# The attention residual and the output bias summed in PSUM by TensorE

## The chip, the cores and the metric

The kernel runs on all 8 cores of one Trainium2 chip, as one launch. A core has five engines that run their own instruction queues and wait for each other by semaphores: TensorE (PE, matmuls, with its weight loads as PEld), VectorE (DVE), ScalarE (ACT), GpSimd (POOL) and SyncE (SP, which issues the loads). Matmul results land in PSUM, eight banks of 512 float32 for each of 128 partitions; everything else lives in SBUF. The metric is the device time in microseconds (us) of the slowest core. Each core computes one of four sequences in full, and half of its tokens in the last layer of experts.

## What is computed

The program is two layers. The reference of the part that matters here, cut to its core:

```python
def _forward(x, Wq, bq, Wk, bk, Wv, bv, Wo, bo, W1, b1, W2, b2, g1, be1, g2, be2, gf, bef):
    for l in range(L):                                  # L = 4, x is 512 tokens by 128 features
        q = (x @ Wq[l] + bq[l]).reshape(B, S, H, HD)    # 16 heads of 8
        ...
        att = _causal_linear_attention(_feature_map(q), _feature_map(k), v)
        x = x + att.reshape(B, S, Dm) @ Wo[l] + bo[l]
        y = x = _ln(x, g1[l], be1[l])
        y = jax.nn.gelu(y @ W1[l] + b1[l], approximate=False)
        y = y @ W2[l] + b2[l]
        x = _ln(x + y, g2[l], be2[l])
    return _ln(x, gf, bef)
```

Ahead of it stands a first block (a pooled attention and a small feed-forward step with its norms), behind it a mixture of eight experts. The line with `Wo` is the one that the change is about. All data are float32.

## The kernel before

A sequence of 512 tokens is worked on as two groups of 256 (`G = 2`, `T = 256`, two tiles of 128 tokens: `NT = 2`). A **unit** is one layer of one group: `u` from 0 to 7, with `layer(u) = u // 2` and `group(u) = u % 2`. Each engine's program is written out as a loop over `u` from 0 to 8, in which the attention of unit `u` is interleaved by hand with the feed-forward part of unit `u - 1`. No scheduler moves anything: an engine takes its instructions in the order of the source and stops at each `wait_ge`.

One pass of the loop on TensorE, in order: project keys, values and queries from `xT` (L393, L403, L399); five `keep_clock` matmuls (L329, the identity times the identity into a bank that nobody reads); transpose the keys (L318); transpose the first norm's result `z1` of unit `u - 1` (L480); the chunk states (L420); the first feed-forward matmuls (L491); the first half of the scores (L433), the denominators (L439), the second feed-forward matmuls (L501), the second half of the scores; then the attention against the earlier chunks (`attend_before`, L452) and within a chunk (`attend_within`, L462), **one `keep_clock` matmul, the transposes of the second norm's result of unit `u - 1`** (`norm2_to_features`, L510, in units 1 to 6 only) and the output projection (`output`, L471), which waits for VectorE's `attT`.

The next pass needs those transposes: ScalarE copies them, scaled and shifted, into `xT` (L786), and only then the next unit's keys can be projected.

The residual of the output projection goes like this. GpSimd keeps a tile `res[:, g]`, which holds the unit's input in token order plus the output bias: `block_residual` for the first layer (L1289) and `residual2` for the others (L1326 and L1330: second norm times `g2`, then plus `be2 + bo`). VectorE's `residual_sum1` waits for the projection and for `res`, adds the two into `y1` (L1051), and takes the statistics of `y1` (L878, L881). ScalarE makes the reciprocal root, and VectorE's `norm1` writes `z1` from `y1` (L886), two instructions of 128 by 128. The profile cuts digits off the names: `y`, `z` and `res` stand for both of a kind, `bank` for every PSUM tile.

VectorE's order in a pass: `residual_sum1(u - 1)`, the values with their bias (`v_tm`, L999), the keys' feature map (L985, L987), `norm1(u - 1)`, the queries' map (L992, L994), the running key sums (L1012), three of four masked key copies (`keys_g`, L1006), the states (L1018 to L1027), eight value copies (L285), the masked scores (L1034), the second residual and norm (L1063, L878, L886), and `attT` (L1045). GpSimd's order: `residual1(u - 1)` (L1316, L1320), the fourth key copy (L1293), the weighed key sums (L1311), eight value copies (L285), `residual2(u - 1)`.

In PSUM the attention result `o_ps` and the output projection `wo_ps` are the two halves of bank 5; the scores' halves are banks 3 and 4.

Of the kernel before, what the change touches and what calls it, by code (L numbers as in the profile page):

```python
# [13 lines left out]
G = 2  # L14
T = S // G
NT = T // 128
# [22 lines left out]
def build(nc, a, out):  # L39
# [6 lines left out]
    with ctx:  # L46
# [6 lines left out]

        ident = sb("ident", [128, 128])
        ones = sb("ones", [128, 128])
        causal = sb("causal", [128, 4, 128])
        same_g = sb("same_g", [128, 4])
        same_g_wide = sb("same_g_wide", [128, C, NC])
# [60 lines left out]
        log_den = sb("log_den", [128, T])  # L119
        inv_T = sb("inv_T", [128, T])  # L120
        attT = sb("attT", [128, T])
        y1 = sb("y1", [128, 2, NT, 128])
        z1 = sb("z1", [128, 2, NT, 128])
        x1T = sb("x1T", [128, 2, T])
        res1 = sb("res1", [128, 2, NT, 128])
# [61 lines left out]
        v_ps, den_ps = banks[2][:, 0:T], banks[0][:, T:2 * T]  # L187
        kv_ps = bank[:, 1:1 + RT, T:T + NT * C]
        s_ps = [banks[3], banks[4]]
        o_ps, wo_ps = banks[5][:, 0:T], banks[5][:, T:2 * T]  # L190
        h_ps = [banks[6 + f // 2][:, f % 2 * T:(f % 2 + 1) * T] for f in range(NF)]
        y2_ps, z1T_ps, z2T_ps = h_ps[0], h_ps[2], h_ps[1]

# [18 lines left out]
        def over_tiles(row):  # L212
# [35 lines left out]
                             "s_kp", "s_qj", "s_ktm"))  # L248
        s_kv, s_kc, s_st, s_ks, s_qk, s_p, s_ld, s_iT, s_att = (
            sem(n) for n in ("s_kv", "s_kc", "s_st", "s_ks", "s_qk", "s_p", "s_ld", "s_iT", "s_att"))  # L250
        s_y1, s_bn1, s_mv1, s_lv1, s_rs1, s_z1, s_x1T, s_h = (
            sem(n) for n in ("s_y1", "s_bn1", "s_mv1", "s_lv1", "s_rs1", "s_z1", "s_x1T", "s_h"))
        s_y2, s_bn2, s_mv2, s_lv2, s_rs2, s_z2, s_xT = (
            sem(n) for n in ("s_y2", "s_bn2", "s_mv2", "s_lv2", "s_rs2", "s_z2", "s_xT"))
        s_shift, s_r1m, s_r1, s_r2m, s_res, s_x2b = (
            sem(n) for n in ("s_shift", "s_r1m", "s_r1", "s_r2m", "s_res", "s_x2b"))

        f_c2, f_res, f_bn, f_mv, f_lv, f_rs, f_g, f_y, f_z = (
# [55 lines left out]
        def _(pe):  # L315
# [126 lines left out]
            def attend_before(u):  # L442

                pe.wait_ge(s_st, u + 1)
                if u:
                    pe.wait_ge(s_y1, u)
                first = 1 if group(u) == 0 else 0
                for n in range(first, NC):
                    for j in range(4):
                        q = slice(32 * j, 32 * j + 32)  # L450
                        before = state[q, u % 2, :, n - 1] if n else state[q, (u - 1) % 2, :, NC - 1]
                        pe.matmul(o_ps[q, n * C:(n + 1) * C], before, qT[q, u % 2, n * C:(n + 1) * C],  # L452
                                  start=(n == first), stop=False, skip_group_check=True)

            def attend_within(u):
# [7 lines left out]
                                       probs[:, u % 2, n, q], start=False, stop=True, skip_group_check=True)  # L463
                mm.then_inc(pe_o, 1)

            def output(u):
                if u == 0:
                    pe.wait_ge(ld_o, 16)
                pe.wait_ge(s_att, u + 1)
                for t in range(NT):  # L470
                    mm = pe.matmul(wo_ps[:, t * 128:(t + 1) * 128], attT[:, t * 128:(t + 1) * 128],  # L471
                                   w_o[:, layer(u), :], start=True, stop=True)
                mm.then_inc(pe_wo, 1)

            def norm1_to_features(u):
# [59 lines left out]
            def expert_up(i):  # L535
                g, e = i // E, i % E
                pe.wait_ge(a_own, g + 1)
                if i == 0:
                    pe.wait_ge(s_y1, UNITS)
                if i >= 3:  # L540
                    pe.wait_ge(a_u, i - 2)
                for f in range(NF):
                    mm = pe.matmul(u_ps[i % 3][:, f * 128:(f + 1) * 128], we_1[:, e, f * 128:(f + 1) * 128],  # L543
                                   ownT[:, g, :], start=True, stop=True)
                mm.then_inc(pe_u, 1)
# [31 lines left out]
            for u in range(UNITS + 1):  # L577
                if u < UNITS:
                    if u != 1:
                        project_keys(u)  # L580
                    project_values(u)
                    if u != 1:
                        project_queries(u)
                        keep_clock(5)
                if u == 0:
                    ffn_to_tokens(1)
                if u < UNITS:
                    keys_to_tokens(u)
                if u == 1:
                    keep_clock(8)  # L590
                if u == UNITS:
                    keep_clock(12)
                if u:
                    norm1_to_features(u - 1)
                if 1 <= u < UNITS:
                    states(u)
                if u == UNITS:
                    keep_clock(3)
                if u == 0:
                    states(u)  # L600
                    keep_clock(4, 5)
                    norm_to_features(5, 2).then_inc(p_x2, 1)
                    keep_clock(0)
                if u:
                    mlp_up(u - 1, (0, 1))
                    mlp_up(u - 1, (2, 3))
                if u < UNITS:
                    scores(u, 0)
                    denominators(u)
                if u:  # L610
                    mlp_down(u - 1, (0, 1))
                    if u == UNITS:
                        own_to_features(0)
                    mlp_down(u - 1, (2, 3))
                if u < UNITS:
                    scores(u, 1)
                    if u == 0:
                        project_keys(1)
                    attend_before(u)
                    attend_within(u)  # L620
                    if u == 0:
                        project_queries(1)
                    keep_clock(1)
                if u and u - 1 < UNITS - G:
                    norm2_to_features(u - 1)
                if u < UNITS:
                    output(u)
# [247 lines left out]
        def _(dve):  # L875
# [171 lines left out]
            def residual_sum1(u):  # L1047
                p = u % 2
                dve.wait_ge(pe_wo, u + 1)
                dve.wait_ge(s_res, u + 1)  # L1050
                dve.tensor_tensor(y1[:, p], tiles(wo_ps), res[:, group(u)], ALU.add).then_inc(s_y1, 1)  # L1051
                dve.wait_ge(s_y1, u + 1)
                stats(y1[:, p], bn1[:, p], mv1[:, p], s_bn1, s_mv1, u + 1)

            def norm1(u):
                p = u % 2
                normalise(z1[:, p], y1[:, p], mv1[:, p], rs1[:, p], s_rs1, s_z1, u + 1)

            def residual_sum2(u):
                p = u % 2  # L1060
# [176 lines left out]
        def _(pool):  # L1237
# [2 lines left out]
            pool.memset(ones[:, :], 1.0).then_inc(c_set, 1)  # L1240
            pool.memset(minus_half[:, :], -0.5).then_inc(c_set, 1)
            pool.memset(att_eps[:, :], ATT_EPS).then_inc(c_set, 1)
            pool.wait_ge(c_set, 4)
            pool.affine_select(out=ident[:, :], in_=ones[:, :], compare_op=ALU.is_equal, fill=0.0, base=0,  # L1244
                               pattern=[[-1, 128]], channel_multiplier=1).then_inc(c_ident, 1)
            pool.affine_select(out=of_head[:, :], in_=ones[:, 0:HEADS], compare_op=ALU.is_ge, fill=0.0, base=0,
# [34 lines left out]
                pool.tensor_tensor((shift_1, shift_2)[k][:, :, :], rows_l[:, :, 2 + 3 * k, :],  # L1281
                                   rows_l[:, :, 3 + 3 * k, :], ALU.add).then_inc(s_shift, 1)

            def block_residual(g):
                pool.wait_ge(d_z, NT * (2 * G + g + 1))
                if g == 0:
                    pool.wait_ge(ld_a, 48)
                    pool.wait_ge(ld_r0, 16)
                pool.tensor_tensor(res[:, g], x2[:, g], over_tiles(rows0[:, 0, :]), ALU.add).then_inc(s_res, 1)  # L1289

            def spread_last_keys(u):
                pool.wait_ge(s_k, u + 1)
                pool.tensor_scalar(keys_g[:, u % 2, :, 3, :], kT[:, u % 2].rearrange("p (n c) -> p n c", c=C),  # L1293
# [26 lines left out]
                pool.tensor_tensor(res1[:, p], res1[:, p], over_tiles(shift_1[:, layer(u), :]), ALU.add)\  # L1320
                    .then_inc(s_r1, 1)

            def residual2(u):
                g = group(u)
                pool.wait_ge(s_z2, NT * (u + 1))
                pool.tensor_tensor(res[:, g], z2[:, u % 2], over_tiles(rows_l[:, layer(u), 4, :]), ALU.mult)\  # L1326
                    .then_inc(s_r2m, 1)
                pool.wait_ge(s_shift, 2)
                pool.wait_ge(s_r2m, u + 1)
                pool.tensor_tensor(res[:, g], res[:, g], over_tiles(shift_2[:, layer(u), :]), ALU.add)\  # L1330
                    .then_inc(s_res, 1)

            def rstd(mv, lv, rs, s_mv, count, s_lv, s_rs, n):

                pool.wait_ge(s_mv, count)
# [11 lines left out]
            for u in range(UNITS):  # L1347
                if u == 1:
                    spread_last_keys(u)
                if u:  # L1350
                    residual1(u - 1)
                if u != 1:
                    spread_last_keys(u)
                weigh_key_sums(u)
                spread_first_values(u)
                pool.wait_ge(s_vg, 8 * (u + 1))
                if u < G:
                    block_residual(u)
                    pool.tensor_tensor(x2b[:, u], x2[:, u], over_tiles(rows0[:, 2, :]), ALU.add).then_inc(s_x2b, 1)
                    sum_rows(u)  # L1360
                if u == UNITS - 2:
                    pool.wait_ge(ld_e, 64)
                    for h in range(HALVES):
                        pool.tensor_scalar(own_ident[:, h, :], ident[:, :], half_col[:, h:h + 1], 1.0, ALU.mult,
                                           ALU.mult).then_inc(g_sel, 1)
                if u and u - 1 < UNITS - G:
                    residual2(u - 1)
            residual1(UNITS - 1)
            final_rstd(1)

# [72 lines left out]
```

## Time and profile before

| | |
|---|---|
| median of 3 runs | 190.93 us (190.82 to 190.95) |
| the profiled execution | 190.28 us |
| its span on the slowest core | 188.5 us (the cores: 185.6 to 188.5) |
| busy: PE, PEld | 166.9 us (89%), 148.2 us (79%) |
| busy: DVE, ACT, POOL | 146.1 us (78%), 107.3 us (57%), 74.4 us (39%) |
| chain that ended last, by engine | PE 50%, DVE 33%, ACT 7% |

A busy share alone does not tell what bounds the time, since two engines can both be busy and wait for each other in turn. The chain is followed back from the last instruction: at each step to what released it, or to the instruction ahead of it on the same engine. A timeline lists an engine's instructions with their start and, in brackets, the idle time ahead and who ended it. Matmuls are pipelined, so the step from one start to the next tells what one costs, and its own duration is longer. A float32 matmul is two instructions, a transpose is one.

### The profile page before, as it was taken

Reading aid. Unit: us, or ns where it says so; the run is one execution under the profiler, and the core shown is the slowest. Engines: PE = TensorE matmul, PEld = TensorE weight load, DVE = VectorE, ACT = ScalarE, POOL = GpSimd, SP = SyncE. Lnnn points to the kernel's source line nnn. Section 1 sums busy time; section 2 is a strip of 40 time slices with the busy share of each in tenths; the row PEclk is TensorE's granted clock in tenths of the full one; section 3 lists DMA queues with packets and bytes.
Section 4 is the critical chain, followed back from the end, with each engine's and each line's share of the span. In section 5 each row is a group of like instructions: output and inputs, shape, how many; then the busy total and the mean of one; then the engine's idle time right before and its main releaser. Section 6 shows DMA issues by size and latency. Waiting matters only on the chain.

```text
span 188.5 us, 6118 instructions; the slowest of 8 cores (185.6 to 188.5 us)
## 1 busy us (share of the span) xinstructions
PE 166.9 (89%) x2494; PEld 148.2 (79%) x2494; DVE 146.1 (78%) x458; ACT 107.3 (57%) x234; POOL 74.4 (39%) x169
## 2 busy tenths in 40 slices
PE   6486858699799899899899899899899999999992
PEld 6355538588798798798798798788788899999982
DVE  1388757989677987988988979979987373899954
ACT  3254343424954965956956956956936546552452
POOL 7960001751863813813814823833704334100020
PEclk9957558879999999999999999999999999999999
DMA  3999873995000000000000000000000000000000
GB/s 77 219 252 161 256 241 72 362 311 166 5 3 0 3 3 2 3 3 3 0 3 3 0 7 2 3 5 0 5 3 0 3 0 0 2 3 0 0 3 28
DMA packets 7852, 10.45 MB, mean 55 GB/s; under 512 B 1168, under 2 KB 4624, under 8 KB 7696
## 3 DMA queue, kind: packets, MB, share of 16 engines
q1 hardware_dynamic: 7824, 10.06, 19.9%
q8 instruction: 20, 0.33, 0.7%
q14 instruction: 8, 0.07, 0.1%
HBM read 9.93 MB, written 0.13 MB: 53 GB/s over the span
## 4 chain that ended last, share of the span: by engine, by line
PE 50%; DVE 33%; ACT 7%; issue 3%; DMA 3%; POOL 1%; SPq 1%; DVEq 0%; ACTq 0%
PE bank L433 8%; DVE keys_g L1006 7%; PE bank L501 7%; PE bank L550 6%; PE bank L543 5%; PE bank L452 4%; DMA x_in<-in_x 3%; PE bank L393 3%; PE bank L329 3%; PE bank L462 3%; DVE bn L878 3%; DVE k_sum L1012 2%; DVE z L886 2%; PE bank L403 2%; PE bank L439 2%
## 5 line engine op out<-in xcount | busy, mean ns | idle before, releaser
L329 PE MATMUL bank<-ident 128*128 128x128 f32 x172 | 26.8, 301 | 1.5 <-POOL ident L1244 1.5
L329 PEld LDWEIGHTS bank<-ident 128*128 128x128 f32 x172 | 24.5, 211 | 2.4 <-POOL ident L1244 1.5
L433 PEld LDWEIGHTS bank<-queries_j,keys_g 128*128 128x128 f32 x128 | 17.0, 205 | 6.3 <-DVE keys_g L1006 5.3
L433 PE MATMUL bank<-queries_j,keys_g 128*128 128x128 f32 x128 | 18.7, 293 | 3.6 <-DVE kv L1018 3.0
L285 POOL COPY values_g<-v_tm 32x64 f32<-32x64 f32 x64 | 17.4, 272 | 5.2 <-POOL qk_sum L1311 1.7
L664 ACT ACTIVATE lv<-mv,ln_eps 128x2 f32<-128x2 f32 (+1 forms) x24 | 7.1, 295 | 18.7 <-DVE mv L881 17.7
L1316 POOL TENSOR_TENSOR res<-z,rows_l 128x256 f32<-128x256 f32 x8 | 6.4, 802 | 28.3 <-DVE z L886 28.3
L851 ACT ACTIVATE hidden<-bank 128x512 f32<-128x512 f32 x16 | 9.5, 597 | 14.0 <-PE bank L543 14.0
L285 DVE COPY values_g<-v_tm 32x64 f32<-32x64 f32 x64 | 15.6, 244 | 2.0
L550 PE MATMUL bank<-we,hidden 128*128 128x128 f32 x128 | 17.1, 277 | 0.0
L543 PE MATMUL bank<-ownT,we 128*128 128x128 f32 x128 | 16.7, 276 | 0.0
L501 PEld LDWEIGHTS bank<-w,hidden 128*128 128x128 f32 x128 | 15.5, 192 | 0.9 <-ACT hidden L766 0.6
L501 PE MATMUL bank<-w,hidden 128*128 128x128 f32 x128 | 15.8, 276 | 0.2 <-ACT hidden L766 0.2
L491 PE MATMUL bank<-x1T,w 128*128 128x256 f32 x64 | 16.0, 392 | 0.0
L550 PEld LDWEIGHTS bank<-we,hidden 128*128 128x128 f32 x128 | 15.6, 192 | 0.0
L543 PEld LDWEIGHTS bank<-ownT,we 128*128 128x128 f32 x128 | 15.4, 192 | 0.0
L1006 DVE TENSOR_SCALAR keys_g<-kT,same_g 128x256 f32<-128x256 f32 x24 | 14.0, 637 | 0.0
L761 ACT ACTIVATE queries_j<-qT 32x256 f32<-32x256 f32 x32 | 13.1, 410 | 0.6
L491 PEld LDWEIGHTS bank<-x1T,w 128*128 128x128 f32 x64 | 11.5, 189 | 1.7 <-ACT x1T L750 0.2
L766 ACT ACTIVATE hidden<-bank,cols_l 128x256 f32<-128x256 f32 x32 | 12.7, 473 | 0.1
L1293 POOL TENSOR_SCALAR keys_g<-kT,same_g 128x256 f32<-128x256 f32 x8 | 4.0, 506 | 21.2 <-DVE kT L987 21.2
L1326 POOL TENSOR_TENSOR res<-z,rows_l 128x256 f32<-128x256 f32 x6 | 4.4, 726 | 19.3 <-DVE z L886 19.3
(190 smaller groups left out, 371.4 us busy)
## 6 DMA issues: line engine op xcount, KB each, us to landing
we<-in_we SPq DMA_DIRECT2D x1, 2048.0 KB, 13.8
rows_l<-in_rows_l SPq DMA_DIRECT2D x1, 1792.0 KB, 14.4
w<-in_w SPq DMA_DIRECT2D x1, 1024.0 KB, 17.7
w_qkv<-in_w_qkv SPq DMA_DIRECT2D x1, 768.0 KB, 7.5
x_in<-in_x SPq DMA_DIRECT2D x2, 128.0 KB, 4.1
w<-in_w SPq DMA_DIRECT2D x1, 256.0 KB, 5.9
w_o<-in_w_o SPq DMA_DIRECT2D x1, 256.0 KB, 15.3
rows<-in_rows SPq DMA_DIRECT2D x1, 192.0 KB, 12.6
```

The source lines that it names most:

```text
L285: return eng.tensor_copy(dst[:, :, r, :, g, :], src[:, :, :, g, :])
L329: pe.matmul(banks[bank][:, 0:128], ident[:, :], ident[:, :], start=True, stop=True)
L433: mm = pe.matmul(s_ps[i][:, k * 128:(k + 1) * 128], keys_g[:, u % 2, n, :, :], queries_j[:, u % 2, n, :, :], start=True, stop=True)
L452: pe.matmul(o_ps[q, n * C:(n + 1) * C], before, qT[q, u % 2, n * C:(n + 1) * C], start=(n == first), stop=False, skip_group_check=True)
L491: mm = pe.matmul(h_ps[f], w_1[:, layer(u), f * 128:(f + 1) * 128], x1T[:, u % 2], start=True, stop=True)
L501: mm = pe.matmul(y2_ps[:, t * 128:(t + 1) * 128], hidden[:, u % 2, f, t * 128:(t + 1) * 128], w_2[:, layer(u), f, :], start=(f == 0 and t ...
L543: mm = pe.matmul(u_ps[i % 3][:, f * 128:(f + 1) * 128], we_1[:, e, f * 128:(f + 1) * 128], ownT[:, g, :], start=True, stop=True)
L550: mm = pe.matmul(y_ps(i), h_e[:, i % 4, f * 128:(f + 1) * 128], we_2[:, i % E, f, :], start=(f == 0), stop=(f == NF - 1))
L761: act.activation(queries_j[q, u % 2, :, j, :], qT[q, u % 2].rearrange("p (n c) -> p n c", c=C), ACT.Copy).then_inc(s_qj, 1)
L766: act.activation(hidden[:, u % 2, f], h_ps[f], ACT.Gelu, bias=cols_l[:, layer(u), 6 + f:7 + f])\
L851: act.activation(h_e[:, i % 4, :], u_ps[i % 3][:, :], ACT.Gelu).then_inc(a_u, 1)
L1006: dve.tensor_scalar(keys_g[:, u % 2, :, g, :], kT[:, u % 2].rearrange("p (n c) -> p n c", c=C), same_g[:, g:g + 1], None, ALU.mult).then_i ...
```

## The change

Before the output projection of a unit, TensorE now writes the bias and the unit's input into `wo_ps`: one matmul of a row of ones with the bias row, over 256 columns, which starts the sum, and for each of the two token tiles a matmul of `xT` with the identity. The projection then adds onto that. The single `keep_clock` matmul in this place goes. VectorE's sum into `y1` goes, its statistics and its first norm read `wo_ps` in PSUM, and GpSimd's `block_residual` and `residual2` go with the tile `y1`. `wo_ps` moves from bank 5 to the first half of bank 3, which the first half of the scores uses at another time of the pass; the waits for `y1` in `attend_before` and `expert_up` go. A memset of `ones_row` is added at GpSimd's start.

```diff
-        o_ps, wo_ps = banks[5][:, 0:T], banks[5][:, T:2 * T]
+        o_ps, wo_ps = banks[5][:, 0:T], banks[3][:, 0:T]
...
                 pe.wait_ge(s_st, u + 1)
-                if u:
-                    pe.wait_ge(s_y1, u)
...
+            def residual1(u):
+                if u == 0:
+                    pe.wait_ge(ld_r0, 16)
+                pe.wait_ge(s_p, 2 * u + 1)
+                row = rows_l[0:1, layer(u) - 1, 6, :] if layer(u) else rows0[0:1, 0, :]
+                pe.matmul(tiles(wo_ps), ones_row[:, 0:128], row.unsqueeze(1).broadcast_to([1, NT, 128]), start=True,
+                          stop=False, skip_group_check=True)
+                for t in range(NT):
+                    pe.matmul(wo_ps[:, t * 128:(t + 1) * 128], xT[:, group(u), t * 128:(t + 1) * 128], ident[:, :],
+                              start=False, stop=False, skip_group_check=True)
...
                     mm = pe.matmul(wo_ps[:, t * 128:(t + 1) * 128], attT[:, t * 128:(t + 1) * 128],
-                                   w_o[:, layer(u), :], start=True, stop=True)
+                                   w_o[:, layer(u), :], start=False, stop=True, skip_group_check=True)
...
-                if i == 0:
-                    pe.wait_ge(s_y1, UNITS)
...
-                    keep_clock(1)
+                    residual1(u)
                 if u and u - 1 < UNITS - G:
                     norm2_to_features(u - 1)
...
                 dve.wait_ge(pe_wo, u + 1)
-                dve.wait_ge(s_res, u + 1)
-                dve.tensor_tensor(y1[:, p], tiles(wo_ps), res[:, group(u)], ALU.add).then_inc(s_y1, 1)
-                dve.wait_ge(s_y1, u + 1)
-                stats(y1[:, p], bn1[:, p], mv1[:, p], s_bn1, s_mv1, u + 1)
+                stats(tiles(wo_ps), bn1[:, p], mv1[:, p], s_bn1, s_mv1, u + 1)
...
-                normalise(z1[:, p], y1[:, p], mv1[:, p], rs1[:, p], s_rs1, s_z1, u + 1)
+                normalise(z1[:, p], tiles(wo_ps), mv1[:, p], rs1[:, p], s_rs1, s_z1, u + 1)
...
-            pool.wait_ge(c_set, 4)
+            pool.memset(ones_row[:, :], 1.0).then_inc(c_set, 1)
+            pool.wait_ge(c_set, 5)
...
-                if u and u - 1 < UNITS - G:
-                    residual2(u - 1)
```

On TensorE, the end of a steady pass and the start of the next, before (L462 is `attend_within`, L329 `keep_clock`, L510 the second norm's transposes, L471 the output projection, L393 the next keys):

```order
L462 MATMUL bank<-probs,values_g 32x32 x32
L329 MATMUL bank<-ident 128x128
L510 MATMUL bank<-ident,z 128x128 x2
L471 MATMUL bank<-w_o,attT 128x128 x2
L393 MATMUL bank<-xT,w_qkv 128x256
```

and after, where the lines have moved by some numbers:

```order
L459 MATMUL bank<-probs,values_g 32x32 x32
L468 MATMUL bank<-rows_l,ones_row 128x256
L471 MATMUL bank<-ident,xT 128x128 x2
L518 MATMUL bank<-ident,z 128x128 x2
L479 MATMUL bank<-w_o,attT 128x128 x2
L392 MATMUL bank<-xT,w_qkv 128x256
```

One matmul ahead of the second norm's transposes has become three, and all else keeps its order. On VectorE, from `attT` to the first norm's `z`, before:

```order
L1045 TENSOR_TENSOR attT<-bank,inv_T 128x256
L1051 TENSOR_TENSOR y<-bank,res 128x256
L878 BN_STATS bn<-y 128x6 x2
L881 BN_AGGR mv<-bn 128x2 x2
L999 TENSOR_TENSOR v_tm<-bank,rows_l 128x256
L985 TENSOR_SCALAR k_min<-k_exp 128x256
L987 SCALAR_TENSOR_TENSOR kT<-bank,bias_one,k_min 128x256
L886 TENSOR_SCALAR z<-y,mv,rs 128x128 x2
```

and after:

```order
L1051 TENSOR_TENSOR attT<-bank,inv_T 128x256
L884 BN_STATS bn<-bank 128x6 x2
L887 BN_AGGR mv<-bn 128x2 x2
L1005 TENSOR_TENSOR v_tm<-bank,rows_l 128x256
L991 TENSOR_SCALAR k_min<-k_exp 128x256
L993 SCALAR_TENSOR_TENSOR kT<-bank,bias_one,k_min 128x256
L892 TENSOR_SCALAR z<-bank,mv,rs 128x128 x2
```

The sum is gone, and the statistics and the norm have the bank as their source; nothing has changed places.

## Rows read from the trace of the kernel before

**Rows 1.** Chain in order of time, a steady unit: start us, us, what.

```profile
2.25 5.83 DMA x_in<-in_x
...
83.66 0.69 PE bank L462 x50
84.35 0.42 PE bank L329 x2
...
86.34 0.46 PE bank L403 x4
86.82 0.42 DVE v_tm L999
...
87.96 0.51 DVE z L886 x2
...
89.83 1.89 DVE keys_g L1006 x3
...
98.12 0.42 PE bank L329 x2
```

**Rows 2.** Timeline of TensorE, the same unit: start, us, engine, line, what, count [idle].

```profile
84.28 0.49 PE L329 MATMUL bank<-ident 128*128 128x128 f32 x2
84.61 0.38 PE L510 MATMUL bank<-ident,z 128*128 128x128 f32 x2
...
86.62 0.60 PE L399 MATMUL bank<-xT,w_qkv 128*128 128x256 f32 x2
87.06 1.28 PE L329 MATMUL bank<-ident 128*128 128x128 f32 x10
88.17 0.38 PE L318 MATMUL bank<-ident,kT 128*128 128x128 f32 x2
```

**Rows 3.** Timeline of VectorE, the same unit.

```profile
83.53 0.60 DVE L886 TENSOR_SCALAR z<-y,mv,rs 128x128 f32<-128x128 f32 x2
...
85.62 0.42 DVE L1051 TENSOR_TENSOR y<-bank,res 128x256 f32<-128x256 f32 x1 [0.80 <-PE bank L471]
```

**Rows 4.** Timeline of TensorE near the end, matmuls of 32 rows among full ones.

```profile
178.72 1.05 PE L569 MATMUL bank<-ffn,qk_sum 32*128 32x8 f32 x8
179.70 1.16 PE L550 MATMUL bank<-we,hidden 128*128 128x128 f32 x8
```

**Rows 5.** Timeline of VectorE at the end, one operation from SBUF and from PSUM.

```profile
185.72 0.35 DVE L1233 TENSOR_SCALAR y_b<-y_b,mv,rs 128x128 f32<-128x128 f32 x1 [0.18 <-ACT rs L666]
186.14 0.41 DVE L1233 TENSOR_SCALAR y_b<-bank,mv,rs 128x128 f32<-128x128 f32 x1
```

**Rows 6.** Timeline of TensorE and VectorE behind unit 0's attention.

```profile
42.92 0.38 PE L329 MATMUL bank<-ident 128*128 128x128 f32 x2
...
43.14 0.61 PE L471 MATMUL bank<-w_o,attT 128*128 128x128 f32 x4
...
44.35 0.41 DVE L1051 TENSOR_TENSOR y<-bank,res 128x256 f32<-128x256 f32 x1
44.80 0.49 DVE L878 BATCH_NORM_STATS2 bn<-y 128x6 f32<-128x128 f32 x2
```

**Rows 7.** Timeline of TensorE and VectorE behind unit 7's attention.

```profile
139.68 0.49 PE L329 MATMUL bank<-ident 128*128 128x128 f32 x2
...
140.31 0.71 PE L471 MATMUL bank<-w_o,attT 128*128 128x128 f32 x4
...
140.85 2.84 PE L329 MATMUL bank<-ident 128*128 128x128 f32 x24
...
143.23 0.60 DVE L886 TENSOR_SCALAR z<-y,mv,rs 128x128 f32<-128x128 f32 x2
...
143.72 0.49 PE L480 MATMUL bank<-ident,z 128*128 128x128 f32 x2
```

**Rows 8.** Chain in unit 1, and the timeline of GpSimd in the steady unit.

```profile
42.91 0.79 DVE keys_g L1006 x3
...
84.28 0.72 POOL L1326 TENSOR_TENSOR res<-z,rows_l 128x256 f32<-128x256 f32 x1 [3.85 <-DVE z L886]
```

More of the change, by code:

```diff
@@ L55, in build @@
         ones = sb("ones", [128, 128])
+        ones_row = sb("ones_row", [1, T])
         causal = sb("causal", [128, 4, 128])
@@ L121, in build @@
         attT = sb("attT", [128, T])
-        y1 = sb("y1", [128, 2, NT, 128])
         z1 = sb("z1", [128, 2, NT, 128])
@@ L250, in build @@
             sem(n) for n in ("s_kv", "s_kc", "s_st", "s_ks", "s_qk", "s_p", "s_ld", "s_iT", "s_att"))
-        s_y1, s_bn1, s_mv1, s_lv1, s_rs1, s_z1, s_x1T, s_h = (
-            sem(n) for n in ("s_y1", "s_bn1", "s_mv1", "s_lv1", "s_rs1", "s_z1", "s_x1T", "s_h"))
+        s_bn1, s_mv1, s_lv1, s_rs1, s_z1, s_x1T, s_h = (
+            sem(n) for n in ("s_bn1", "s_mv1", "s_lv1", "s_rs1", "s_z1", "s_x1T", "s_h"))
         s_y2, s_bn2, s_mv2, s_lv2, s_rs2, s_z2, s_xT = (
             sem(n) for n in ("s_y2", "s_bn2", "s_mv2", "s_lv2", "s_rs2", "s_z2", "s_xT"))
-        s_shift, s_r1m, s_r1, s_r2m, s_res, s_x2b = (
-            sem(n) for n in ("s_shift", "s_r1m", "s_r1", "s_r2m", "s_res", "s_x2b"))
+        s_shift, s_r1m, s_r1, s_x2b = (sem(n) for n in ("s_shift", "s_r1m", "s_r1", "s_x2b"))
         f_c2, f_res, f_bn, f_mv, f_lv, f_rs, f_g, f_y, f_z = (
@@ L1282, in sum_rows @@
                                    rows_l[:, :, 3 + 3 * k, :], ALU.add).then_inc(s_shift, 1)
[L1284 to L1289, printed above, removed]
             def spread_last_keys(u):
@@ L1321, in residual1 @@
                     .then_inc(s_r1, 1)
[L1323 to L1331, printed above, removed]
             def rstd(mv, lv, rs, s_mv, count, s_lv, s_rs, n):
@@ L1356, in _ @@
                 pool.wait_ge(s_vg, 8 * (u + 1))
+                if u == 0:
+                    pool.wait_ge(ld_a, 48)
+                    pool.wait_ge(ld_r0, 16)
                 if u < G:
-                    block_residual(u)
+                    pool.wait_ge(d_z, NT * (2 * G + u + 1))
                     pool.tensor_tensor(x2b[:, u], x2[:, u], over_tiles(rows0[:, 2, :]), ALU.add).then_inc(s_x2b, 1)
```

## The prediction

> **What bounds the kernel now.** I read the chain of waits first, then the timelines of TensorE and VectorE around the output projection, and only then the busy shares. The chain of one unit is a closed ring [rows 1]: TensorE's `attend_within` (L462), the single `keep_clock` matmul (L329), the transposes of the second norm, ScalarE's copy into `xT`, the key and value projections (L403), then VectorE from `v_tm` over the first norm's `z` and the three `keys_g` writes to the scores (L433), after which TensorE runs without a gap to the next `attend_within`. The ring closes every 13.8 us (the L329 in [rows 1] at 84.35 has its successor at 98.12), and it goes round for units 1 to 6, in each of which `norm2_to_features(u - 1)` stands behind the point that the change edits. So a step lying on the ring is paid six times, and a step beside it is paid nothing. The reader should look for which of the two holds for each edited instruction.
>
> For the edited place on TensorE, [rows 2] show that nothing separates `attend_within` from the `keep_clock` matmul at 84.28 and the transposes at 84.61: TensorE does not wait for the second norm there. That norm on VectorE started at 83.53 and took 0.60, so it ended at 84.13 [rows 3], 0.48 us ahead of the transposes. What stands between `attend_within` and the transposes is therefore on the ring in full.
>
> For the edited place on VectorE, [rows 1, 3]: the sum `y` ran from 85.62 for 0.42 us, and behind its statistics `v_tm` starts at 86.82. In the chain, `v_tm` follows the value projection L403, which ends at 86.80. VectorE was ready just about then, and TensorE released it. So `y` and the statistics lie beside the ring.
>
> **The change part by part.** *Removed from TensorE:* one 128-column matmul per unit. Ten instructions (five matmuls) take from 87.06 to 88.17 [rows 2], so one is 1.11 / 5 = 0.22 us.
>
> *Added to TensorE in the same place:* a bias row of 256 columns and two identity matmuls of 128. A 256-column matmul is the step from 86.62 to 87.06 [rows 2], 0.44 us; two of 128 columns are 2 x 0.22 = 0.44. Net without any further cost: 0.44 + 0.44 - 0.22 = 0.66 us per unit, on the ring, so 6 x 0.66 = 3.96 us. I take the 128-column cost for a matmul that adds to what is in PSUM, since L329 and the transposes behind it show no other rate.
>
> *The row has one contraction row, and no such matmul is in the trace.* The nearest are those of 32 rows, L569 [rows 4]: they start at 178.72, eight instructions at 0.11 end their issue at 179.61, and the full-height matmul behind them starts at 179.70. That is 0.09 us for the change of shape. Today one such change stands between `attend_within` and `keep_clock` (84.28 to 84.61 is 0.33 where 0.22 is usual) and stays; the row would add one more, from itself to the identity matmuls. I take 0.09 per unit, 6 x 0.09 = 0.54 us; the bounds are nothing (0) and two changes (1.08).
>
> *VectorE's first norm now reads PSUM:* two instructions per unit, on the ring. The trace has that very operation from either memory at its end [rows 5]: 0.35 us from SBUF and 0.41 from PSUM, each alone. So 0.06 x 2 x 6 = 0.72 us; 0 if the difference hides in the overlap of the pair (0.51 for both in the chain).
> The Trainium skill ("VectorE: DVE Perf Modes", section "Why PSUM operands drop a tier") says that a float32 operand in PSUM holds VectorE to its single rate, where the same scalar operation from SBUF may run at twice it; this speaks against the edit, and the pair of rows agrees by its 0.06 us. Without that rule and its row the sum below would be 4.5 in place of 5.2.
>
> *Removed from VectorE:* the add into `y1`, 0.42 us per unit. In the steady units it is worth nothing: its cover is the wait of `v_tm` for TensorE, and TensorE gets later, so the cover grows. Statistics from PSUM lie in the same cover.
>
> *Removed from GpSimd:* two adds and multiplies per unit over the residual, and a wait of VectorE for them. GpSimd sat idle for 3.85 us until VectorE's norm released the first of them at 84.28 [rows 8], and what it does next is released by the first norm, in the same way; worth nothing.
>
> *The removed wait of `attend_before` and of the first expert* for `y1` was met long before; the added wait on `s_p` is one that `attend_within` has just waited out. Both nothing. The memset of `ones_row` goes ahead of the identity at the start, while the chain waits for the input until 8.08 us [rows 1]: nothing.
>
> *Unit 0* has no second norm behind the edited place. TensorE reaches L329 at 42.92 and L471 at 43.14 [rows 6], and VectorE starts `y` only at 44.35, when its own queue allows. After the change L471 starts at 42.92 + 0.44 + 0.09 + 0.44 = 43.89 and ends 0.75 later than before; L471 took 0.61 from 43.14, so it ends near 44.50, and the statistics follow at 44.52 in place of 44.80. They feed the reciprocal root and the key copies of unit 1, which are on the chain: a gain of 0.28 us, once (bounds 0 and 0.45).
>
> *Unit 7* has none behind it either, but its output projection L471 waited only until 140.31 for `attT` [rows 7]. TensorE comes to the place at 139.68; with the first change of shape, 0.11, the new three take it to 139.68 + 0.11 + 0.44 + 0.09 + 0.44 = 140.76, which is 0.45 later. The saved add gives VectorE just that back, so `z` stays near 143.23, but twelve `keep_clock` matmuls follow L471 and end 0.45 later, at 140.85 + 24 x 0.11 + 0.45 = 143.94; the transposes L480 move from 143.72 to about 144.00. A loss of 0.28 us (bounds 0.15 and 0.46).
>
> **Sum:** 3.96 + 0.54 + 0.72 - 0.28 + 0.28 = 5.2 us slower. The profiled execution took 190.28 us (188.5 of span and 1.8 around it), so it would become 195.5; the median of the runs before is 190.93, 0.65 above the profiled one, and on it the forecast is 196.1.
>
> **The rivals.** (a) *GpSimd gets out of VectorE's way: faster.* Three `keys_g` writes take 1.89 us in the steady unit [rows 1] and 0.79 in unit 1 [rows 8], with the same shapes. If what stretches them is GpSimd's work beside them, and that work gets less, up to 1.10 us per unit comes back, 6.6 in all: 196.1 - 6.6 = 189.5. It decides from 5.2 / 6 = 0.87 us per unit on, that is when each write falls by 0.29. Against it: what the change removes from GpSimd ran behind the second norm (L1326 at 84.28 [rows 8]), 5 us ahead of `keys_g`, and what runs beside `keys_g` stays, released by the same `z`.
> The Trainium skill ("SBUF — State Buffer", section "Who interferes with whom") says that VectorE in its two-port modes and GpSimd lock each other out for a whole instruction; the 1.89 against 0.79 agrees that something blocks, and by that rule alone the time would be the 189.5 only if the freed instructions were the blocking ones.
> (b) *The matmuls on TensorE are covered.* If the transposes were released by the second norm and not by TensorE's own order, the 3.96 + 0.54 would vanish, and 0.72 - 0.28 would be left: 191.4. It needs a norm that ends 0.75 later than the 84.13 of [rows 3].
> (c) *Only the columns cost:* no change of shape, no dearer norm. 3.96 + 0 + 0 - 0.45 + 0.15 = 3.7, so 194.6; this is the low end of the forecast. With two changes of shape, the full price of PSUM, no gain at unit 0 and 0.46 at unit 7 it is 3.96 + 1.08 + 0.72 + 0.46 = 6.2, so 197.1; this is its high end.
> (d) *The one-row matmul is dearer than any row shows,* by more than 0.2 us each: above 197.4.
>
> **How the numbers follow.** Forecast with its bounds (c) 0.83; (a) 0.04; (b) 0.05; (d) 0.08. The range is that of (c) with 0.1 to 0.3 us for the scatter of the runs: 194.5 to 197.4. About 0.2% (0.4 us) is what a measurement of this kernel can tell from no change. Faster by more than that has (a), 0.04; within it part of (b), 0.02; slower the rest, 0.94.
>
> **What would show it.** In the profile after, the period of the ring should be 13.8 + 0.66 + 0.09 + 0.12 = 14.7 us. The start of the second norm's transposes should lie 1.08 us behind the end of `attend_within`'s issue in place of 0.33; VectorE should wait longer ahead of `v_tm` (0.42 from the lost add and 0.75 from TensorE); the pair of `z` should take about 0.63 in the chain. If the transposes follow VectorE instead, (b) was right; if the three `keys_g` writes fall below 1.6 us, (a) was. The forecast is wrong if TensorE's three new matmuls together take under 0.5 us or over 1.2.

## The result, and the profile after

The changed kernel takes 195.85 us (median, 195.80 to 196.09), the kernel before 190.92 (190.82 to 190.95): a ratio of 1.0262, 95% interval 1.0244 to 1.0279. That is 4.9 us slower; the forecast was 5.2, 196.1 in a range of 194.5 to 197.4.
The ring is the one of [rows 1], with the new matmuls in it. The chain of waits after, the unit that answers to [rows 1] (start us, us, what):

```profile
85.00 0.69 PE bank L459 x50
85.69 0.62 PE bank L468 x2
86.31 0.64 PE bank L471 x4
...
88.53 0.46 PE bank L402 x4
...
90.16 0.64 DVE z L892 x2
...
92.21 1.89 DVE keys_g L1012 x3
...
100.50 0.62 PE bank L468 x2
```

Behind `attend_within` (L459) the row (L468) and the two identity matmuls (L471) take the place of `keep_clock`. The successor of the L468 at 85.69 is at 100.50: this pass takes 14.81 us, where [rows 1] had 13.77. Passes alternate a little in both kernels (the second group of a layer has a few instructions more), so I use the mean of five, from unit 2's `keys_g` in the chain to unit 7's: 62.12 to 131.33 before and 62.45 to 136.74 after, 13.84 and 14.86 us. The pass is 1.02 us longer; 0.87 was forecast.

TensorE's timeline there, against [rows 2]:

```profile
85.62 0.69 PE L468 MATMUL bank<-rows_l,ones_row 1*128 1x256 f32 x2
86.25 0.71 PE L471 MATMUL bank<-ident,xT 128*128 128x128 f32 x4
86.79 0.38 PE L518 MATMUL bank<-ident,z 128*128 128x128 f32 x2
```

From the start of the first edited instruction to the transposes it was 0.33 us and is 1.17: the row takes 0.63 to the next start, the identity matmuls 0.54. VectorE's timeline, against [rows 3]:

```profile
87.66 0.49 DVE L884 BATCH_NORM_STATS2 bn<-bank 128x6 f32<-128x128 f32 x2 [1.50 <-PE bank L479]
...
89.01 0.42 DVE L1005 TENSOR_TENSOR v_tm<-bank,rows_l 128x256 f32<-128x256 f32 x1 [0.64 <-PE bank L402]
...
90.07 0.72 DVE L892 TENSOR_SCALAR z<-bank,mv,rs 128x128 f32<-128x128 f32 x2
90.71 0.28 DVE L998 TENSOR_SCALAR q_min<-q_exp 128x256 f32<-128x256 f32 x1
```

The add is gone, and VectorE now waits 1.50 us for the projection (0.80 before) and 0.64 us for the values: what was saved became idle time. The first norm takes 0.64 us to the next instruction's start, 0.51 before. GpSimd's row that answers to [rows 8] shows the same: its first instruction of the pass waits for the first norm's `z`, after 9.17 us of idle time.

```profile
90.94 0.73 POOL L1313 TENSOR_TENSOR res<-z,rows_l 128x256 f32<-128x256 f32 x1 [9.17 <-DVE z L892]
```

Unit 0, against [rows 6], timelines of TensorE and VectorE:

```profile
41.70 0.70 PE L398 MATMUL bank<-xT,w_qkv 128*128 128x256 f32 x2
42.33 0.69 PE L468 MATMUL bank<-rows,ones_row 1*128 1x256 f32 x2
42.95 0.71 PE L471 MATMUL bank<-ident,xT 128*128 128x128 f32 x4
43.50 0.61 PE L479 MATMUL bank<-w_o,attT 128*128 128x128 f32 x4
...
44.15 0.50 DVE L884 BATCH_NORM_STATS2 bn<-bank 128x6 f32<-128x128 f32 x2 [0.39 <-PE bank L479]
```

The projection starts 1.17 us behind the place of the edit, where it was 0.22, and the statistics wait for it. The query projection ahead of the row (L398) takes 0.63 us as well, where its step was 0.54 (42.38 to 42.92). Over the eight cores, from the start of unit 0's `attend_within` to the statistics it is 3.24 us after and 3.21 before: the add's removal gave nothing here. Unit 7, against [rows 7]:

```profile
145.08 0.69 PE L468 MATMUL bank<-rows_l,ones_row 1*128 1x256 f32 x2
...
149.38 0.38 PE L488 MATMUL bank<-ident,z 128*128 128x128 f32 x2
```

From the edited place to the first norm's transposes it is 4.30 us; it was 143.72 - 139.68 = 4.04.

A word on the yardstick. The time is that of the slowest core, and the cores come to the first key projection at different times: between 25.09 and 27.89 us in the profile before, 25.27 and 27.23 after. From there to the end they need nearly the same: 160.3 to 160.7 us before, 166.5 to 167.3 after. The mean of the eight spans moves less from run to run than the time, so with each experiment I give it beside the time, as a difference to the kernel before measured with it. In the two profiles the mean went from 187.0 to 193.3 us, by 6.3, more than the time did: 5.07 of it in the five passes from unit 2's `keys_g` to unit 7's, 0.95 in the pass ahead of them, 0.51 behind unit 7's `keys_g`. Of the last, 0.4 need not be the change's: three of the eight cores take 58.4 us there and the others 57.4 to 57.5 (57.3 on all eight before), and in the first two experiments below, on the old kernel, two or three cores take 58.2 to 58.6 as well.

### The profile page after: what moved, and what is told of

The parts are those of the page before. It is cut to its first block, busy times and chain, and to the rows that moved or that the text cites. A ratio compares the mean times of both kernels' runs of the same rounds, so it can differ in the third digit from the quotient of the medians.

```text
span 194.1 us, 6140 instructions; the slowest of 8 cores (192.4 to 194.1 us)
## 1 busy us (share of the span) xinstructions
PE 172.4 (89%) x2526; PEld 151.6 (78%) x2526; DVE 144.5 (74%) x450; ACT 107.9 (56%) x234; POOL 64.1 (33%) x156
## 4 chain that ended last, share of the span: by engine, by line
PE 56%; DVE 29%; ACT 7%; DMA 3%; issue 3%; POOL 1%; SPq 1%; DVEq 0%; ACTq 0%
PE bank L432 9%; PE bank L509 7%; DVE keys_g L1012 6%; PE bank L556 6%; PE bank L549 5%; PE bank L449 4%; PE bank L459 3%; PE bank L392 3%; PE bank L471 3%; DMA x_in<-in_x 3%; PE bank L468 3%; DVE z L892 3%; DVE k_sum L1018 2%; DVE bn L884 2%; PE bank L438 2%
## 5 line engine op out<-in xcount | busy, mean ns | idle before, releaser
L1313 POOL TENSOR_TENSOR res<-z,rows_l 128x256 f32<-128x256 f32 x8 | 6.2, 771 | 64.4 <-DVE z L892 64.4
L328 PE MATMUL bank<-ident 128*128 128x128 f32 x156 | 22.8, 297 | 1.8 <-POOL ident L1248 1.8
L328 PEld LDWEIGHTS bank<-ident 128*128 128x128 f32 x156 | 21.9, 213 | 2.3 <-POOL ident L1248 1.8
L284 DVE COPY values_g<-v_tm 32x64 f32<-32x64 f32 x64 | 15.0, 235 | 2.0
L499 PE MATMUL bank<-x1T,w 128*128 128x256 f32 x64 | 15.9, 391 | 0.0
L499 PEld LDWEIGHTS bank<-x1T,w 128*128 128x128 f32 x64 | 11.5, 189 | 1.7 <-ACT x1T L756 0.2
L884 DVE BATCH_NORM_STATS2 bn<-bank 128x6 f32<-128x128 f32 x16 | 4.0, 290 | 10.6 <-PE bank L479 10.6
L792 ACT ACTIVATE xT<-bank,cols_l 128x256 f32<-128x256 f32 x6 | 3.4, 564 | 14.2 <-PE bank L518 14.2
```

Of the source, the lines that this page charges most:

```text
L284: return eng.tensor_copy(dst[:, :, r, :, g, :], src[:, :, :, g, :])
L328: pe.matmul(banks[bank][:, 0:128], ident[:, :], ident[:, :], start=True, stop=True)
L499: mm = pe.matmul(h_ps[f], w_1[:, layer(u), f * 128:(f + 1) * 128], x1T[:, u % 2], start=True, stop=True)
L884: dve.bn_stats(bn[:, t, :], src[:, t, :]).then_inc(s_bn, 1)
```

## The experiments

All were timed beside the kernel before. "Pass" is read as above, from unit 2's `keys_g` of the chain to unit 7's; for the two moved kernels, whose chain doesn't hold `keys_g`, it is the mean of four undisturbed steps of `attend_within`.

| kernel | time, us | before, us | ratio, 95% interval | mean span, to before | pass, us |
|---|---|---|---|---|---|
| before | 190.8 | | | | 13.84 |
| before, four keep_clock | 195.04 | 190.84 | 1.0209 (1.0167 to 1.0251) | +4.4 | 14.51 |
| before, no keep_clock | 189.65 | 190.84 | 0.9926 (0.9896 to 0.9957) | -0.9 | 13.73 |
| after, transposes first | 193.84 | 190.84 | 1.0175 (1.0126 to 1.0225) | +3.6 | 14.53 |
| after, matmuls moved | 195.23 | 190.84 | 1.0215 (1.0166 to 1.0264) | +3.9 | 14.00 |
| after, once more | 196.22 | 190.53 | 1.0318 (1.0278 to 1.0358) | +5.8 | 14.86 |
| after, no bias row | 191.06 | 190.53 | 1.0039 (1.0009 to 1.0068) | +1.0 | 14.23 |
| after, norm from SBUF | 194.91 | 190.53 | 1.0258 (1.0216 to 1.0300) | +4.9 | 14.73 |
| after, moved, mended | 192.36 | 190.53 | 1.0106 (1.0058 to 1.0153) | +1.9 | 14.02 |
| after, no new matmuls | 190.64 | 190.68 | 1.0012 (0.9985 to 1.0039) | 0.0 | 14.01 |

The theory: the change is paid on TensorE behind `attend_within`, six times, plus the norm from PSUM. The rivals: the price is PSUM's or GpSimd's and place doesn't matter; the transposes wait for the second norm and not for TensorE.

**Three more matmuls in the old kernel.**

```diff
-                    keep_clock(1)
+                    keep_clock(4)
```

> The kernel before, with four keep_clock matmuls in the edited place in place of one: three more matmuls of 128 columns, and no other edit (no row of one, no norm from PSUM, GpSimd and VectorE untouched). If TensorE's time in this place is on the ring, each of units 1 to 6 gets 3 x 0.22 = 0.67 us longer, 4.0 in all, and unit 7 some 0.1 to 0.3: about 195.1 us against 190.9. If what the change costs comes from its reads of PSUM, the bank, or the change of shape alone, this kernel stays at 190.9.

It took 195.04 us. Timeline of TensorE:

```profile
86.02 1.16 PE L329 MATMUL bank<-ident 128*128 128x128 f32 x8
87.02 0.38 PE L510 MATMUL bank<-ident,z 128*128 128x128 f32 x2
```

The transposes start 1.00 us behind the first filler in place of 0.33, and the pass is 14.51 - 13.84 = 0.67 us longer: 3 x 0.22. With nothing changed on VectorE or GpSimd and no row of one, most of the loss is there. TensorE's time in this place is on the ring.

**No matmul there at all.**

```diff
-                    keep_clock(1)
```

> The kernel before without the keep_clock matmul in the edited place. If TensorE's own order releases the second norm's transposes, 6 x 0.22 = 1.3 us go: 189.6. If the norm on VectorE releases them, nothing goes: 190.9. If the clock falls without the filler, the granted clock in units 1 to 6 drops below 1.00 and the time rises above 190.9.

It took 189.65 us, faster than both kernels. The granted clock in units 2 to 7 stays at 1.00 on all eight cores; in unit 1 it fell on one, the profiled one, to 0.72 over 6 us, so whether the filler guards the clock now and then is left open. And the pass lost 0.11 us, half of the 0.22. The timelines of VectorE, TensorE and ScalarE show what is late next:

```profile
83.60 0.44 PE L510 MATMUL bank<-ident,z 128*128 128x128 f32 x2
83.71 0.42 DVE L1044 TENSOR_TENSOR attT<-bank,inv_T 128x256 f32<-128x256 f32 x1 [0.26 <-PE bank L462]
84.07 0.57 ACT L785 ACTIVATE xT<-bank,cols_l 128x256 f32<-128x256 f32 x1 [1.26 <-PE bank L510]
84.19 0.71 PE L471 MATMUL bank<-w_o,attT 128*128 128x128 f32 x4 [0.15 <-DVE attT L1044]
...
84.73 0.66 PE L393 MATMUL bank<-xT,w_qkv 128*128 128x256 f32 x2
```

ScalarE has `xT` at 84.64, but the key projection stands behind the output projection, which now waits for `attT` and lets it go at 84.73. So the transposes are released by TensorE, as the theory had it, and a second wait, for VectorE's `attT`, takes over 0.1 us later.

**The same matmuls behind the transposes.**

```diff
-                    residual1(u)
                 if u and u - 1 < UNITS - G:
                     norm2_to_features(u - 1)
                 if u < UNITS:
+                    residual1(u)
                     output(u)
```

> The changed kernel with the three new matmuls behind the second norm's transposes instead of ahead of them. The transposes then start 0.22 us earlier than in the kernel before, and ScalarE's copy runs beside the new matmuls (about 1.05 us with their changes of shape); what is left on the ring is the later start of the key projection, about 0.5 us, and the norm from PSUM, 0.13. 6 x 0.6 = 3.7: about 194.3 counted from 190.9, some 1.5 to 2.5 us below the changed kernel's 195.85. If place doesn't matter (the price is PSUM's or GpSimd's), it stays at 195.85.

193.84 us, 2.0 below the changed kernel, and a pass of 14.53. Its chain of waits:

```profile
87.03 0.37 PE bank L518 x2
87.40 0.62 PE bank L468 x2
88.02 0.64 PE bank L471 x4
88.67 0.45 PE bank L479 x4
89.11 0.43 PE bank L392 x2
```

ScalarE's copy into `xT` is no longer in the chain: TensorE's own queue is, up to the keys (L392). The order of the same instructions is worth a third of the pass's loss, so place matters.

**The matmuls where TensorE has slack.** The output projection gets bank 0, queries and denominators share the upper half of bank 5, and `residual1(u)` goes behind the first norm's transposes.

```diff
-        q_ps = banks[0][:, 0:T]
+        q_ps = banks[5][:, T:2 * T]
...
-        v_ps, den_ps = banks[2][:, 0:T], banks[0][:, T:2 * T]
+        v_ps, den_ps = banks[2][:, 0:T], banks[5][:, T:2 * T]
...
-        o_ps, wo_ps = banks[5][:, 0:T], banks[3][:, 0:T]
+        o_ps, wo_ps = banks[5][:, 0:T], banks[0][:, 0:T]
...
                 pe.wait_ge(s_st, u + 1)
+                pe.wait_ge(s_ld, u + 1)
...
                 if 1 <= u < UNITS:
+                    residual1(u)
                     states(u)
...
-                    if u == 0:
-                        project_queries(1)
-                    residual1(u)
```

> The changed kernel with the three new matmuls in a place where TensorE has slack: behind the first norm's transposes of the pass, before the states and the first feed-forward matmuls, where TensorE later waits 0.5 to 0.7 us for VectorE's kv. For that the output projection has bank 0 to itself, and queries and denominators share the upper half of bank 5. By the ring theory the pass loses the keep_clock's 0.22, gains 0.13 for the norm from PSUM and 0 to 0.2 for what the slack doesn't hold: 190.4 to 191.7 us. If the matmuls cost wherever they stand, it is near 195.9.

This missed by far: 195.23 us. The steady pass did what was expected, 13.93 to 14.06 us. Much of the loss lay in what my edit did to units 0 and 1: unit 1's queries had moved behind unit 0's output projection, and ScalarE's `q_exp` of unit 1 started 14.3 to 14.5 us behind that of unit 0, where it is 12.1 to 12.9 in the kernel before. On five of the eight cores the four matmuls of L499 in unit 1 then took 3.4 to 3.6 us where they take 2.0, at a granted clock of 0.50 to 0.60. And in one pass TensorE stopped.

**Once more, with units 0 and 1 mended.** Unit 1's queries go to bank 7.

```diff
-        q_ps = banks[5][:, T:2 * T]
+        q_ps = [banks[7 if u == 1 else 5][:, T:2 * T] for u in range(UNITS)]
...
                 if u < UNITS:
+                    if u == 0:
+                        project_queries(1)
+                        residual1(u)
                     output(u)
```

> The moved matmuls again, with units 0 and 1 left as in the changed kernel: unit 1's queries go to the upper half of bank 7, so that their projection again stands ahead of unit 0's output projection, and unit 0's own residual stands behind it. In the first moved version a steady pass took 13.94 to 14.06 us where the kernel before takes 13.85 and the changed one 14.86; the rest of its loss was in units 0 and 1 (queries 1.3 us later, then matmuls at the lower clock on five cores) and in one stop of TensorE of 0.7 to 1.3 us that no engine released. With the first mended: 6 x 0.15 = 0.9 us over the kernel before, 191.8, and 1 us more if the stop is there again. If the matmuls cost wherever they stand, it stays above 195.

192.36 us. This stretch of its chain, in a steady pass, runs on TensorE alone:

```profile
101.72 1.11 PE bank L328 x10
102.83 0.22 PE bank L317 x2
103.05 0.43 PE bank L488 x2
103.48 0.62 PE bank L468 x2
104.11 0.64 PE bank L471 x4
104.75 0.68 PE bank L419 x40
105.43 1.92 PE bank L499 x8
```

VectorE has left this stretch of the chain (`attT` is still in it, earlier in the pass): the 1.26 us of L468 and L471 fill what TensorE had spare, and the pass is 0.18 us over the kernel before in place of 1.02. With the same matmuls elsewhere, the change costs a fifth per pass. The stop is here too, on all eight cores at the same instruction (0.7 to 1.3 us). On the profiled core, the timeline of TensorE:

```profile
83.48 0.32 PE L460 MATMUL bank<-probs,values_g 128*32 128x32 f32 x11 [1.27 <-issue]
```

A window behind it (its length, then the busy time of PE, PE's loads, DVE, ACT and so on with their counts; the number ahead of the last two is the granted clock):

```profile
83.00:88.00 5.00, 4.37 (x27) 3.73 (x27) 1.97 (x8) 1.44 (x5) 0.00 (x0) 0.66 0.00 0
```

Nothing that the profile shows released it, and in the 5 us behind it the granted clock is 0.66 of 2.4 GHz on this one core. What the stop is was not tried; its 0.7 to 1.3 us cover what this version, at 192.36, lies above the 191.8 that its pass would give.

**The changed kernel again, and two of its terms.**

> The changed kernel once more, beside the three edits of it below on one chip. By the sum of its own trace (ring 1.0 us longer for units 1 to 6, unit 7 0.3) it is 6.3 us over the kernel before on the mean of the cores' spans, while the slowest core, which decides the time, was 4.9 over. If that gap is the scatter of the cores' starts, the difference of the means is 6.3 again and the times lie 5 to 6.3 apart: 195.8 to 197. If some stage really became faster, the means differ by 5 only.

196.22 us against 190.53, with means 5.8 apart: between the two answers, nearer to the ring's. The changed kernel's mean span is nearly the same in both measurements, 193.3 and 193.1, so the first pair of medians, 4.9 apart, is at the low end of what this change costs. The difference between the two measurements I put down to the cores' starts, without having shown it.

```diff
-                row = rows_l[0:1, layer(u) - 1, 6, :] if layer(u) else rows0[0:1, 0, :]
-                pe.matmul(tiles(wo_ps), ones_row[:, 0:128], row.unsqueeze(1).broadcast_to([1, NT, 128]), start=True,
-                          stop=False, skip_group_check=True)
...
-                              start=False, stop=False, skip_group_check=True)
+                              start=(t == 0), stop=False, skip_group_check=True)
```

> The changed kernel without the bias row: the identity matmuls start the sum (the output bias is left out of what is computed). In the changed kernel's trace the row takes 0.63 us from its start to the next matmul's, and the two identity matmuls 0.54. Without the row the change of shape from attend_within stays, so 1.17 becomes about 0.56 and the ring loses 0.6 us: 6 x 0.6 = 3.7, and 0.2 to 0.5 at units 0 and 7: about 191.8 us if the changed kernel is at 195.85. If a row of one costs its columns alone (0.44), 2.6 go: 193.2.

191.06 us. Timeline of TensorE:

```profile
83.93 0.71 PE L468 MATMUL bank<-ident,xT 128*128 128x128 f32 x4
84.48 0.38 PE L515 MATMUL bank<-ident,z 128*128 128x128 f32 x2
```

0.55 us in place of 1.17, and a pass of 14.23 in place of 14.86: one row of bias costs 0.62 us per pass, 0.18 more than its 256 columns. It is the dearest single part of the change; without it the loss falls from 5.8 to 1.0 on the mean of the spans. (Part of that, about 0.4, is unit 0: the statistics then start early enough to give the add's gain.)
The Trainium skill ("TensorEngine Tiling (Array Packing)", section "Key Properties") says that changing the array's tiling drains TensorE. The 0.18 us around the row, once into it and once out of it, agrees.

The kernel before has the same price without a row of one, beside [rows 4], in TensorE's timeline:

```profile
176.84 1.06 PE L543 MATMUL bank<-ownT,we 128*128 128x128 f32 x8
177.73 1.06 PE L550 MATMUL bank<-we,hidden 128*128 128x128 f32 x8
...
180.79 1.05 PE L569 MATMUL bank<-ffn,kT 32*128 32x8 f32 x8
```

Eight full-height instructions take 0.89 us from start to start among their like (176.84 to 177.73), 0.99 ahead of a change of shape (177.73 to 178.72) and 1.09 between two changes (179.70 to 180.79), so a change costs about 0.10 us on either side. The row's 0.63 for 0.44 of columns fits that; no run times a row of one away from a change, so a price of its own, beyond this, is not excluded.

```diff
+                dve.tensor_copy(y1[:, p], tiles(wo_ps)).then_inc(s_y1, 1)
...
-                normalise(z1[:, p], tiles(wo_ps), mv1[:, p], rs1[:, p], s_rs1, s_z1, u + 1)
+                dve.wait_ge(s_y1, u + 1)
+                normalise(z1[:, p], y1[:, p], mv1[:, p], rs1[:, p], s_rs1, s_z1, u + 1)
```

> The changed kernel with a copy of the output projection from PSUM into y1 on VectorE, behind the statistics, and the first norm reading that copy in SBUF. The copy (0.4 us) falls into the 0.64 us that VectorE waits ahead of v_tm, and the norm on the ring gets its two-instruction time back, 0.51 for 0.64: 6 x 0.13 = 0.8 us less, 195.05 against 195.85, by one instruction more. If VectorE's time there counted, it would be 6 x 0.3 = 1.8 us more.

194.91 us, a pass of 14.73: 0.13 less. VectorE's timeline:

```profile
87.37 0.39 DVE L1058 COPY y<-bank 128x256 f32<-128x256 f32 x1
88.09 0.42 DVE L1006 TENSOR_TENSOR v_tm<-bank,rows_l 128x256 f32<-128x256 f32 x1 [0.33 <-PE bank L403]
...
89.15 0.59 DVE L893 TENSOR_SCALAR z<-y,mv,rs 128x128 f32<-128x128 f32 x2
89.66 0.29 DVE L999 TENSOR_SCALAR q_min<-q_exp 128x256 f32<-128x256 f32 x1
```

An instruction more made the kernel faster: the copy falls into the wait ahead of `v_tm`, and the norm takes 0.51 us again. So the norm's term is as large as the pair in [rows 5] had it.

**VectorE's and GpSimd's part alone.**

```diff
-                    residual1(u)
+                    keep_clock(1)
...
-                                   w_o[:, layer(u), :], start=False, stop=True, skip_group_check=True)
+                                   w_o[:, layer(u), :], start=(t == 0), stop=True, skip_group_check=True)
```

> The changed kernel's edits on VectorE and GpSimd alone: the single keep_clock matmul is back in its place, and TensorE adds neither the unit's input nor the bias (both are left out of what is computed). If the add of y1 and GpSimd's residual lay beside the ring, taking them away gives nothing there, and the pass is longer by the norm's 0.13 alone: 13.97 us for 13.84, with 0.2 to 0.4 less once at unit 0, where the add stood on the chain: about 0.4 to 0.6 us over the kernel before. If the removed instructions were worth something on the ring, the pass is shorter than 13.84: by 0.4 for the add, that is 2 us or more in all.

190.64 us against 190.68, and the pass is 14.01, 0.16 longer than before. The stages tell why the sum is nothing: over the eight cores, the stretch from the first key projection to unit 2's `keys_g` takes 33.5 us where it took 33.9 (mostly the add's gain at unit 0), the five passes 70.0 where it was 69.2, and from unit 7's `keys_g` to the end it is 57.05 on seven cores where it was 57.30. In a steady pass, VectorE's timeline:

```profile
84.28 0.50 DVE L884 BATCH_NORM_STATS2 bn<-bank 128x6 f32<-128x128 f32 x2 [0.80 <-PE bank L479]
...
85.48 0.42 DVE L1005 TENSOR_TENSOR v_tm<-bank,rows_l 128x256 f32<-128x256 f32 x1 [0.49 <-PE bank L402]
```

VectorE waits 0.49 us ahead of `v_tm`: the add's time, turned into a wait. Twenty-two instructions fewer on VectorE and GpSimd bring nothing on the ring.

## Why the prediction was right, and where its terms were off

*What bounds.* Right. The transposes are released by TensorE's own order: filler added there costs 0.22 us each per pass, and rival (b) fell with it. Taking the last filler away gives only half of its 0.22, since `attT` is late next; the prediction had not looked there, as it had nothing to take away.

*Columns, 0.66 per pass.* Right: three extra matmuls of the same columns gave 0.67.

*The change of shape, 0.09 per pass.* The mechanism fits and its size was half of what was found: into and out of the row it is 0.18, as the kernel without the row shows. The prediction had read [rows 4] only up to the start of the matmul behind the change, 0.09; the rows beside them, shown with that kernel, have some 0.10 more in that matmul's own time. Rival (c), columns alone, fell with this and with the norm's price; (d), a row dearer by more than 0.2 us, did not come true, but the three matmuls' 1.17 us are close to the 1.2 that the prediction had named as a sign of being wrong.

*The norm from PSUM, 0.12.* Right: 0.13, by the copy that gives it back.

*Not in the sum:* some 0.03 us in a pass. VectorE's and GpSimd's part alone makes the pass 0.16 longer, of which the norm has 0.13. The running key sums (`k_sum`) fit the rest: in the chain of the changed kernel they take 0.70 us in four of six passes where they took 0.63 or 0.66. Why, I did not test.

*VectorE's add and GpSimd's work, nothing on the ring.* Right, shown alone: the add became a wait of 0.49 us. Rival (a) fell: the three `keys_g` writes take 1.89 us in every steady pass of the changed kernel as before.

*Unit 0, a gain of 0.28.* This step failed. From the edited place TensorE's three matmuls, with both changes of shape, arrive at the projection 0.95 us later and not 0.75, the query projection ahead of the row takes another 0.09, and the statistics wait for them to the end of what the add had taken: 3.24 us for 3.21. The gain is there when the matmuls are not (0.4 us in the kernel without them).

*Unit 7, a loss of 0.28.* Right to the transposes: 0.26 from the place of the edit to the first norm's transposes. To the end of the kernel 0.15 is left of it, on the five cores without the late stretch.

The pass came out longer than forecast by 0.15, which is 0.9 in six passes, and the gain of 0.28 at unit 0 was missing; with both, the sum of 5.2 would have been 6.4. The mean of the spans moved by 6.3 in the two profiles, 5.9 of it without the late stretch of three cores, and by 5.8 beside the experiments. The time of the slowest core moved by 4.9 here and by 5.7 there. So the ring and its causes were forecast rightly, but that 5.2 lies so near to 4.9 is in part luck: two misses of the sum in the same direction, against a slowest core that moved by less than the mean.

## What to carry to other kernels

Work moved from an engine that waits to an engine on the ring is paid in full, however few its instructions: 0.84 us of TensorE per pass bought idle time on two others. Ask of the place, not of the engine: with the same matmuls where TensorE had slack the pass lost a fifth as much, and a copy added in VectorE's slack made the kernel faster. The bias as a matmul of one row cost its 256 columns like a full one, 0.44 us, and 0.18 for the change of shape around it. What beats both kernels here is to take the one filler matmul out of the ring (189.65 us).

## What had not been expected of the hardware

The change of shape is paid on both sides: the same eight full-height instructions take 0.89 us among their like, 0.99 ahead of a change and 1.09 between two, and the one-row matmul adds 0.18 us to its columns, though the instructions ahead of it are themselves of another shape. And in both moved kernels TensorE stopped once for 0.7 to 1.3 us in the middle of `attend_within`, on every core at the same instruction and with no releaser in the profile, and on one core the clock behind it was granted at 0.66. No other kernel here shows a stop of that length there; one core of the kernel with the transposes first stopped for 1.9 us in unit 0's `attend_before`. Some 0.7 to 1.4 us ahead of each of these stops the trace has a 16 KB packet of the queue that the profile calls `instruction`, but such packets go by in other passes without a stop, so the cause is open.
